# Edge stage of a graph block: the same-target matrix built on ScalarE a chunk ahead instead of on VectorE

## The edit

VectorE's comparison is gone. ScalarE builds `same` for chunk c + 1 in its list for chunk c, between the gather index and the copy of the weights: eight Abs instructions of 128 columns, one per tile, write the absolute difference of target numbers to `apart` in bf16, and one Relu of 1024 columns makes 1 - difference, cut at zero. `same` has two buffers. SyncE's reload of the target row `dlb` now also waits for the exponents of the next chunk.

```diff
--- before.py
+++ after.py
@@ -705,6 +705,7 @@
         s_dt, s_z, s_q = own("onehot_ready"), own("z_ready"), own("relu_att_ready")
         s_lg, s_t1, s_ei, s_exp = own("logits_ready"), own("logits_transposed"), own("exponents_ready"), own("exp_ready")
         s_tk, s_ac, s_same, s_y = own("weights_turned_back"), own("weights_copied"), own("same_dst_ready"), own("rows_weighted")
+        s_apart = own("dst_distances_ready")
         s_o, s_evo = own("segment_sum_ready"), own("segment_sum_copied")
         s_st = [own("state_stored0"), own("state_stored1")]
         s_neutral, s_cu, s_sh = own("neutral_ready"), own("edge_counts_ready"), own("edge_counts_shifted")
@@ -735,7 +736,8 @@
             penb = sb("penb", [TS * H, NB, P + 1], c=c)
             dlb = sb("dlb", [P, NB, TS * P], BF16, c=c)
             onehot = sb("onehot", [P, 2, HS, P], F32R, c=c)
-            same = sb("same", [P, TS, P], c=c)
+            same = sb("same", [P, 2, TS, P], c=c)
+            apart = sb("apart", [P, TS, P], BF16, c=c)
             state = sb("state", [P, 2, HS, SW], c=c)
             ix = sb("gather_index", [P, NB, TS], I32, c=c)
             shf = sb("shift", [P, 2, P], c=c)
@@ -801,7 +803,7 @@
                         if t % HS == 0:
                             pe.wait_ge(s_y, c * 2 + t // HS + 1)
                         pe.wait_ge(s_evo, c * 8 + t + 2)
-                        nc.tensor.matmul(ob[t % 2][:, 0:XW], same[:, t, :], xl[:, k, t, :], start=True, stop=True).then_inc(s_o, 1)
+                        nc.tensor.matmul(ob[t % 2][:, 0:XW], same[:, k % 2, t, :], xl[:, k, t, :], start=True, stop=True).then_inc(s_o, 1)
                     if there(c, 1):
                         turn_back(c + 1)
                     if there(c, 3):
@@ -850,8 +852,21 @@
                 def exp(c):
                     act.wait_ge(s_ei, c + 1)
                     nc.scalar.activation(ex_out[:, :], ex_in[:, :], ACT.Exp).then_inc(s_exp, 1)
+                def equal(c, i, k):
+
+                    act.wait_ge(s_dlb[k], 16 * (i + 1))
+                    act.wait_ge(s_o, c * 8 + 24)
+                    if not isinstance(c, int) or c:
+                        act.wait_ge(s_same, c)
+                    for t in range(TS):
+                        m = nc.scalar.activation(apart[:, t, :], dlb[:, k, t * P:(t + 1) * P], ACT.Abs, scale=-1.0,
+                                                 bias=dl_s[:, bass.ds(c * TS + t, 1)])
+                    m.then_inc(s_apart, 1)
+                    act.wait_ge(s_apart, c + 1)
+                    nc.scalar.activation(same[:, k % 2, :, :], apart[:, :, :], ACT.Relu, scale=-1.0, bias=ones[:, 0:1]).then_inc(s_same, 1)
                 for k in range(NB):
                     index(k, k)
+                equal(0, 0, 0)
                 exp(0)
 
                 def body(c, i, k):
@@ -859,6 +874,8 @@
                         for h in range(2):
                             act.wait_ge(s_row[k][h], 16 * HS * (i + 1))
                         index(c + NB, k)
+                    if there(c, 1):
+                        equal(c + 1, i + (k + 1) // NB, (k + 1) % NB)
                     act.wait_ge(s_tk, c + 1)
                     nc.scalar.activation(xl[:, k, :, F:XW], tk[:, 0:TS * H].rearrange("p (t h) -> p t h", h=H), ACT.Copy).then_inc(s_ac, 1)
                     act.wait_ge(s_y, c * 2 + 2)
@@ -888,6 +905,8 @@
                 def body(c, i, k):
                     if there(c, NB):
                         sp.wait_ge(s_same, c + 1)
+                        alone(sp)
+                        sp.wait_ge(s_ei, c + 1)
                         alone(sp)
                         loads(c + NB, k)
                     for h in range(2):
@@ -982,10 +1001,6 @@
                     k3, i3 = (k + 3) % NB, i + (k + 3) // NB
                     if there(c, 1):
                         logits(c + 1, k1)
-                    dve.wait_ge(s_o, c * 8 + 32)
-                    dve.wait_ge(s_dlb[k], 16 * (i + 1))
-                    nc.vector.tensor_tensor(same[:, :, :], dlb[:, k, :].rearrange("p (t e) -> p t e", t=TS),
-                                            dl_s[:, bass.ds(c * TS, TS)].unsqueeze(2).broadcast_to([P, TS, P]), ALU.is_equal).then_inc(s_same, 1)
                     if there(c, 3):
                         hot(c + 3, i3, k3, 0)
                     dve.wait_ge(s_ac, c * 3 + 2)
```

## The program it belongs to

```python
src = concat([edge_index[0], loop]); dst = concat([edge_index[1], loop])
e = leaky_relu(x_l[src] + x_r[dst], 0.2)
logits = einsum('ehc,hc->eh', e, att)               # 4 heads of 64
m = segment_max(logits, dst)
a = exp(logits - m[dst])
denom = segment_sum(a, dst)
alpha = a / denom[dst]
out = segment_sum(alpha[:, :, None] * x_l[src], dst) + bias
```

## Baseline

| | before |
|---|---|
| time, median of 3 runs | 4349.91 us (4346.91 to 4351.28) |
| profiled execution: time, span | 4342.27 us, 4340.6 us |
| TensorE busy, share of span | 2989.1 us, 69% |
| VectorE busy | 2846.3 us, 66% |
| ScalarE busy | 1354.3 us, 31% |
| GpSimd busy | 2250.4 us, 52% |

### Profiler output for the unedited kernel

How to read it: one execution, slowest core, us unless ns; L and a number is a source line. 1 busy time by engine, 2 the same in 40 slices (tenths; PEclk the granted TensorE clock), 3 DMA queues, 4 the chain that set the end, 5 groups by cost and what they waited for, 6 DMA issues and landing times. The chain is left out here.

```text
span 4340.6 us, 64410 instructions
## 1 busy us (share of the span) xinstructions
PE 2989.1 (69%) x14601; PEld 2106.6 (49%) x14602; DVE 2846.3 (66%) x5056; ACT 1354.3 (31%) x3567; POOL 2250.4 (52%) x2595
## 2 busy tenths in 40 slices
PE   4879999999996489998200000000778989999988
PEld 2345555555564255555100000000465689999966
DVE  5979999999996664445444444444553278888842
ACT  1523333333331123222000000000232268888831
POOL 1367777777773430002777777776402733333354
PEclk9989999999997679999655555555858999999999
DMA  4857777777777630002666666666340278788843
GB/s 116 270 180 229 238 231 237 231 237 232 234 234 225 155 77 9 15 18 71 208 210 206 206 213 207 205 205 206 101 159 28 92 214 239 235 240 237 235 145 106
DMA packets 546190, 774.57 MB, mean 178 GB/s; under 512 B 65944, under 2 KB 444973, under 8 KB 546107
## 3 DMA queue, kind: packets, MB, share of 16 engines
q1 hardware_dynamic: 443099, 478.60, 34.4%
q0 software_dynamic: 103008, 294.97, 23.3%
HBM read 486.43 MB, written 286.91 MB: 178 GB/s over the span
## 5 line engine op out<-in xcount | busy, mean ns | idle before, releaser
L834 POOL DMA_INDIRECT xl<-xl_tab,gather_index x832 | 819.1, 985 | 263.9 <-issue 193.1
L1860 POOL DMA_INDIRECT mb<-xp_tab,max_gather_index x784 | 750.8, 958 | 240.5 <-issue 225.2
L1936 PE MATMUL agg_turned<-ident,last_max 128*128 128x128 f32 x2 | 0.7, 434 | 944.5 <-PEq L1780 944.5
L804 PE MATMUL segment_sum<-xl,same 128*128 128x260 f32 x1664 | 468.2, 405 | 24.3 <-ACT state L872 8.6
L1936 PEld LDWEIGHTS agg_turned<-ident,last_max 128*128 128x128 f32 x2 | 0.3, 202 | 945.2 <-issue 945.2
L772 PE MATMUL zp<-xl,ident 128*128 128x512 f32 x832 | 439.5, 610 | 17.9 <-DMA xl<-xl_tab,gather_index 9.2
L2697 POOL CAST ew_split<-ew_raw 128x256 fp32r<-128x256 f32 x458 | 211.3, 462 | 373.3 <-DVE ew_split L2655 225.7
L2583 PE MATMUL eh<-xt,ew_split 128*128 128x256 f32 x2736 | 397.8, 281 | 7.2 <-DVE xt L2659 7.2
L2568 PE MATMUL ey<-ew_split,eh_split 128*128 128x256 f32 x2736 | 394.5, 280 | 0.2 <-DVE eh_split L2673 0.2
L1888 DVE SCALAR_TENSOR_TENSOR mb<-mb,keep 128x256 f32<-128x256 f32 x672 | 326.4, 486 | 90.2
L775 PE MATMUL zp<-xr_hi,onehot 128*128 x832 | 385.4, 485 | 0.0
(11 more groups left out here) (444 smaller groups left out, 5946.0 us busy)
## 6 DMA issues: line engine op xcount, KB each, us to landing
soft_tab<-state SPq DMA_DIRECT2D x208, 528.0 KB
max_tab<-mb SPq DMA_DIRECT2D x112, 896.0 KB
ew_raw<-in_L_ffn_W1p SPq DMA_DIRECT2D x228, 256.0 KB, 4.8
ew_raw<-in_L_ffn_W2p SPq DMA_DIRECT2D x114, 256.0 KB, 5.3
ew_raw<-in_L_ffn_W2p SPq DMA_DIRECT2D x57, 512.0 KB, 6.2
dlb<-dl_tab SPq DMA_DIRECT2D x104, 256.0 KB, 3.5
slot_x<-slot_zeros SPq DMA_DIRECT2D x19, 768.0 KB, 20.0
xs<-slot_x SPq DMA_DIRECT2D x57, 256.0 KB, 3.8
```

The source lines that it names most:

```text
L804: nc.tensor.matmul(ob[t % 2][:, 0:XW], same[:, t, :], xl[:, k, t, :], start=True, stop=True).then_inc(s_o, 1)
L834: pool.indirect_dma_start(xl[:, k, t, :], None, xl_tab, bass.IndirectOffsetOnAxis(ix[:, k, t:t + 1], 0)).then_inc(s_row[k][t // HS], 16)
L1860: pool.indirect_dma_start(mb[:, b, t, :], None, xp_tab, bass.IndirectOffsetOnAxis(ix[:, b, t:t + 1], 0)).then_inc(s_mrow[b], 16)
```

## Timing with the edit

The edit cost 1.2% of the run time.

The changed kernel takes 4399.07 us (median, 4395.57 to 4403.45) against 4348.41 us of the kernel before beside it: a ratio of 1.0118, 95% interval 1.0101 to 1.0136. It is about 51 us slower. The profiled execution has a span of 4396.6 us, 56.0 more than before.

What follows compares the result with a forecast made beforehand. The prediction took TensorE's own work, 10.16 us a chunk, to bound the edge stage, with the changed ring at 9.8 us below it. 104 chunks x 0.18 us gained 19 us, giving 4331 us, range 4312 to 4368.

Steps and rivals of the forecast that it cites:

- The removed comparison, 127 us of VectorE's time: Edge stage: removing VectorE's comparison, 1.226 us a chunk, would be worth 127 us only if VectorE alone set the pace.
- The ring and its fixed parts: Edge stage's closed chain of steps: evictions to weights 4.57 us, products to evictions 2.60; with the building 9.8, under TensorE's 10.16.
- The building at 2.6 us: New ScalarE work ahead of the weights: eight Abs at 0.16 us, Relu of 1024 columns at 1.1, with drain 2.6 us.
- The other side, as it was named: Abs hardly overlap, 0.28 us each, addresses from registers: building 3.5 us, ring 10.7, kernel about 4387; slower given 0.20.
- The gain of 0.18 us a chunk: Edge stage: the pace falls by about 0.18 us a chunk from TensorE's idle time, 104 x 0.18 = 19 us.
- a wait of 0.34 us: TensorE's segment sums wait 0.34 us for ScalarE's evictions, which start behind late weighted rows; named as its idle time's cause.

## Review

### Why the prediction was wrong

The main cause of the loss: the building of the same-target matrix, 3.54 us of ScalarE's time in each chunk, was put ahead of the copy of the weights, in the ring evictions - building - weights - products - evictions. That ring then took 10.78 us, more than the 10.2 us of TensorE's own work, and became the pace of the edge stage (10.36 to 10.89 us a chunk, 104 times). With the same instructions put behind the copy of the weights the kernel took 4330.5 us, 8.6 below the kernel before beside it (4339.1): the whole loss of 51 us went with the place.

- **The removed comparison, 127 us of VectorE's time, would not be worth that: right.** With the building off the ring VectorE's list is 1.2 us a chunk shorter, and it idles 1.11 us a chunk until TensorE has used the former one-hot matrices.
- **The ring and its fixed parts: right.** Evictions to weights were put at 4.57 us and products to evictions at 2.60; the kernel after shows 4.42 + 0.21 = 4.63 us around the building, and 2.61.
- **The building at 2.6 us: the step that failed.** Eight Abs were priced at 0.16 us each, by estimate from the steps between copies of 16 and of 260 columns out of PSUM, none of which has a column as operand. That estimate was low even by its own figures: 0.13 us at 16 columns and 0.28 at 260 give 0.20 at 128 on a straight line. (The 0.13 was a misreading too: half of the 0.26 us of two copies; less the duration of one, 0.18, the step is 0.08, and the line gives 0.17.) An Abs here steps at 0.295 us: 0.114 for its 128 columns, 0.096 for the column operand and 0.085 that is neither. Eight times 0.135 more is 1.08 us; the rest of the building, the Relu and the drain, came 0.14 lower than estimated, and the building was 3.54 us instead of 2.6. The ring, put at 9.8 us, became 10.78 and crossed TensorE's 10.16. When only five of the eight Abs were left the building took 2.66 us at the same place, and the kernel 4334.3 us, ratio 0.999: at the predicted size the change does no harm.
- **The other side, as it was named, is what happened, but not for its reason.** Abs at 0.28 us, a building of 3.5 and a ring of 10.7 were to give 4387 us; measured were 0.295, 3.54, 10.78 and 4399. The price was put down to little overlap and to addresses from registers; with a fixed address an Abs steps at the same 0.295 us, so the near hit in size is in part luck. It had got a chance of 0.20 because the cheap price was taken as the likely one.
- **The gain of 0.18 us a chunk: too large as well.** It took all of TensorE's idle time as recoverable, and put it down to a wait of 0.34 us that was read from one chunk. Such a wait comes in one chunk of four: in the kernel before TensorE's turn was already 10.29 to 10.30 us in 65 turns of 86, and 10.58 to 10.68 in the 21 others, and with the building out of the way it was 10.28 to 10.30 in all. With the building out of the way TensorE still idled 9.9 us before the segment sums in the 900 us, where it had idled 16.8: (16.8 - 9.9)/87 = 0.08 us a chunk, 8 us in all, close to the 8.6 us measured. So even a building of the estimated size would not have given 4331 from 4350; by the ratio with five Abs, 0.999, it gives by estimate some 4346.

The Trainium skill, "ScalarE: Activation LUTs", section "Rules for kernel authors", budgets about 0.3 us for an activation with a bias column plus 0.83 ns per element: for 128 columns that is an estimate of 0.41 us. The trace comes near it for one instruction alone (388 ns); back to back they step at 0.295 us.

The Trainium skill, "VectorE: DVE Perf Modes", section "The TRN2 errata — SBUF-src ops pay a fixed extra latency per instruction", gives ScalarE, from SBUF to SBUF, 224 cycles plus the elements at 1.2 GHz, by estimate 293 ns for 128 columns. The trace shows 296 ns for the Copy, which has no column, and 92 ns more for the Abs, which has one.

### What to carry to other kernels

Work moved to an engine that is a third busy can still cost time, if it stands in a ring that is close to the pace: look at what stands behind it in that engine's list, and add up the ring through it. Here the free place was one instruction further on, behind the copy on which VectorE depended. Price many short instructions from rows of the same form, operands included: eight short ones with a column each took 0.295 us apiece where other forms had led to 0.16, and a ring within half a microsecond of the pace turned that into a loss. And count how often a wait comes before taking it as a part of every turn: the one that was to be won here came once in four.

### What the runs showed of the hardware

- On ScalarE an address from a register did not cost anything that can be seen (0.295 us a step with and without). The column operand cost about 0.09 us per instruction and column, in a long instruction (2 x 87 ns of 1122) as in a short one (0.096 us of 0.295). Relu, Gelu and Identity of one shape with one column each took the same (631 to 635 ns).
- Eight Abs, a Relu, Copies and an Exp alternated in each chunk without a table load between them: the loads by line are the same in number in the kernels before and after, with one at the line of the Exp for all 104 chunks. The Trainium skill, "ScalarE: Activation LUTs", section "Table sets: the hidden batching unit", puts Relu and Abs into every set; the trace agrees.
- GpSimd's and VectorE's times moved against each other: GpSimd's mean gather was 987 ns before, 950 in the kernel after and 981 with the building behind the weights, while VectorE's one-hot instruction, of the same shape in all three, took 482, 547 and 485 ns. With the building behind the weights each gather during which a one-hot instruction ran took about 1.1 us and the others 0.95. What the two share, and what decides which of them is lengthened, was not tried.
